# First attention layer: separate early-loaded copies of x for statistics and residual, value heads in column-alternating order, 20 tiles per loop turn

### What is the reference?

```python
x = x + attn_a(layernorm(x))
# in attn_a: second layernorm, qkv = xn @ w_qkv, rope on q and k, then per segment:
def step(carry, inp):
    mem, z = carry
    scores = einsum('bhnd,bhmd->bhnm', q_s, k_s) * SCALE          # causal mask
    sdpa = einsum('bhnm,bhmd->bhnd', softmax(scores), v_s)
    sq = elu1(qn_s)
    num = einsum('bhnk,bhkv->bhnv', sq, mem)
    den = einsum('bhnk,bhk->bhn', sq, z)[..., None]
    out = beta * num / (den + 1e-06) + (1.0 - beta) * sdpa         # beta = sigmoid(mem_beta)
    sk = elu1(kn_s)
    prev_v = einsum('bhnk,bhkv->bhnv', sk, mem) / einsum('bhnk,bhk->bhn', sk, z)[..., None]
    mem = mem + einsum('bhnk,bhnv->bhkv', sk, v_s - prev_v)
    z = z + sk.sum(axis=2)
# out of all segments @ w_out is what the residual is added to
```

### What was edited?

Three things are changed in layer a. The residual has a buffer of its own, `xres`, loaded behind the store of the tile four before; `xin` is reloaded as soon as the normalised tile has been made from it. The 16 value matmuls of a tile, which go by head, are ordered so that neighbours write opposite halves of the output partitions. The loop body holds 20 tiles (`SEGS = 5` segments of four groups) and is run 3 times in place of 15. Beside these, beta is applied in `read_num` in two small operations in place of three.

```diff
-            with eng.Fori(0, NSEG - 1) as s:
-                for g in range(NG):
-                    step(s * NG + g, g, s)
+            with eng.Fori(0, (NSEG - 1) // SEGS) as r:
+                for k in range(SEGS * NG):
+                    step(r * (SEGS * NG) + k, k % NG, r * SEGS + k // NG)
...
+            def load_residual(g, s):
+                sp.dma_start(xres[:, g, :], rows_of(x, g, s)).then_inc(s_xres[g], 16)
+
+            def reload(t, g, s):
+                sp.wait_ge(s_xhat, t + 1)
+                load(g, s + 1)
...
-            with sp.Fori(0, NSEG - 1) as s:
+            for g in range(NG):
+                load_residual(g, 0)
+            for g in range(NG):
+                reload(g, g, 0)
+            with sp.Fori(0, NSEG - 2) as s:
                 for g in range(NG):
-                    store(s * NG + g, g, s)
-                    load(g, s + 1)
+                    t = s * NG + g
+                    store(t, g, s)
+                    load_residual(g, s + 1)
+                    reload(t + NG, g, s + 1)
...
-                nc.vector.tensor_scalar(dq[:, 0, :].rearrange("p (b c) -> p b c", b=4), R[:, :, :, DA], 1e-6, None,
-                                        ALU.add).then_inc(s_dq, 1)
-                dve.wait_ge(s_dq, count(t, 3, 1))
+                by_bank = lambda ap: ap.rearrange("p (b c) -> p b c", b=4)
+                nc.vector.scalar_tensor_tensor(by_bank(dq[:, 0, :]), R[:, :, :, DA], 1e-6, by_bank(bexp[:]),
+                                               ALU.add, ALU.mult).then_inc(s_dq, 1)
+                dve.wait_ge(s_dq, count(t, 2, 1))
                 nc.vector.reciprocal(dq[:, 1, :], dq[:, 0, :]).then_inc(s_dq, 1)
-                dve.wait_ge(s_dq, count(t, 3, 2))
-                nc.vector.tensor_tensor(dq[:, 2, :], dq[:, 1, :], beta[:], ALU.mult).then_inc(s_dq, 1)
...
                 dve.wait_ge(s_y, count(t))
                 dve.wait_ge(s_st[g], s * 16 + 16)
-                nc.vector.tensor_tensor(xout[:, g, :], ps[:, OUT_BANK, 0:P], xin[:, g, :], ALU.add).then_inc(s_x1, 1)
+                dve.wait_ge(s_xres[g], s * 16 + 16)
+                nc.vector.tensor_tensor(xout[:, g, :], ps[:, OUT_BANK, 0:P], xres[:, g, :], ALU.add).then_inc(s_x1, 1)
...
                 pe.wait_ge(s_pT, count(t))
-                for h in range(HA):
-                    a, hp = h // HP, h % HP
+                for k in range(HA):
+                    hp, a = k // 2, k % 2
+                    h = a * HP + hp
                     rows = slice(DA * a, DA * (a + 1))
                     last = nc.tensor.matmul(ps[rows, ATTEND_BANK + hp // 4, P * (hp % 4):P * (hp % 4 + 1)], v[:, g, h * DA:(h + 1) * DA],
                                             pT[:, 2 * hp + a, :], start=False, stop=True, skip_group_check=True)
```

More of the change, by code:

```diff
@@ L46, in attn_a_layer @@
         xin = sb("a_xin", [P, NG, D])
+        xres = sb("a_xres", [P, NG, D])
         xout = sb("a_xout", [P, NG, D])
@@ L87, in attn_a_layer @@
         rdk = sb("a_rdk", [P, HA])
-        dq = sb("a_dq", [P, 3, HA])
+        dq = sb("a_dq", [P, 2, HA])
         pv_ = sb("a_prevv", [P, INNER])
@@ L96, in attn_a_layer @@
         s_x = [sem(f"a_x{g}") for g in range(NG)]
+        s_xres = [sem(f"a_xres{g}") for g in range(NG)]
         s_st = [sem(f"a_st{g}") for g in range(NG)]
@@ L139, in attn_a_layer @@
         AHEAD = 4
+        SEGS = 5
         def count(t, each=1, part=1):
@@ L204, in _ @@
                 load(g, 0)
-            with sp.Fori(0, NSEG - 1) as s:
-                for g in range(NG):
-                    store(s * NG + g, g, s)
-                    load(g, s + 1)
+            for g in range(NG):
[3 more added lines that the diff above has]
+            with sp.Fori(0, NSEG - 2) as s:
+                for g in range(NG):
+                    t = s * NG + g
+                    store(t, g, s)
+                    load_residual(g, s + 1)
+                    reload(t + NG, g, s + 1)
+            for g in range(NG):
+                store((NSEG - 2) * NG + g, g, NSEG - 2)
+                load_residual(g, NSEG - 1)
             for g in range(NG):
@@ L306, in read_num @@
                 dve.wait_ge(s_num, count(t))
-                nc.vector.tensor_scalar(dq[:, 0, :].rearrange("p (b c) -> p b c", b=4), R[:, :, :, DA], 1e-6, None,
-                                        ALU.add).then_inc(s_dq, 1)
-                dve.wait_ge(s_dq, count(t, 3, 1))
+                by_bank = lambda ap: ap.rearrange("p (b c) -> p b c", b=4)
+                nc.vector.scalar_tensor_tensor(by_bank(dq[:, 0, :]), R[:, :, :, DA], 1e-6, by_bank(bexp[:]),
+                                               ALU.add, ALU.mult).then_inc(s_dq, 1)
+                dve.wait_ge(s_dq, count(t, 2, 1))
                 nc.vector.reciprocal(dq[:, 1, :], dq[:, 0, :]).then_inc(s_dq, 1)
-                dve.wait_ge(s_dq, count(t, 3, 2))
-                nc.vector.tensor_tensor(dq[:, 2, :], dq[:, 1, :], beta[:], ALU.mult).then_inc(s_dq, 1)
-                dve.wait_ge(s_dq, count(t, 3, 3))
+                dve.wait_ge(s_dq, count(t, 2, 2))
                 for a in range(2):
                     last = nc.vector.tensor_tensor(on[:].rearrange("p (q j a d) -> p a q j d", q=2, a=2, d=DA)[:, a], R[:, 2 * a:2 * a + 2, :, 0:DA],
-                                                   dq[:, 2, a * HP:(a + 1) * HP].rearrange("p (q j) -> p q j", q=2).unsqueeze(3).broadcast_to([P, 2, HP // 2, DA]), ALU.mult)
+                                                   dq[:, 1, a * HP:(a + 1) * HP].rearrange("p (q j) -> p q j", q=2).unsqueeze(3).broadcast_to([P, 2, HP // 2, DA]), ALU.mult)
                 last.then_inc(s_on, 1)
```

### What did one profiled run look like?

The page is one execution under the profiler, slowest core; times in us unless marked ns, Lnnn a source line. Parts: engine busy times, 40 slices in busy tenths (PEclk is TensorE's granted clock), DMA queues, the critical chain, the costliest instruction groups (busy, mean ns, idle before and its releaser), DMA issues. The chain is left out here.

```text
span 3101.6 us, 102138 instructions
## 1 busy us (share of the span) xinstructions
PE 2599.0 (84%) x44065; PEld 1776.9 (57%) x44225; DVE 1978.5 (64%) x3530; ACT 1596.7 (51%) x2243; POOL 1053.4 (34%) x728
## 2 busy tenths in 40 slices
PE   5888888888888888888888748999999999999977
PEld 4666666666666666666666624555555555555543
DVE  4666666666666666666666547666666666666663
ACT  4544545544455454445445325555555555555554
POOL 5545545545454455445445311111111111111110
PEclk8999999999999999999999979999999999999998
DMA  1000000000000000000000030000000000000000
GB/s 35 8 8 8 8 8 7 7 8 8 8 8 6 8 8 8 8 7 7 8 8 8 5 93 8 19 18 18 18 18 18 18 18 18 18 18 18 18 12 8
DMA packets 58484, 42.84 MB, mean 14 GB/s; under 512 B 7419, under 2 KB 52006, under 8 KB 58150
## 3 DMA queue, kind: packets, MB, share of 16 engines
q1 hardware_dynamic: 58150, 37.49, 4.2%
HBM read 28.31 MB, written 8.39 MB: 12 GB/s over the span
## 5 line engine op out<-in xcount | busy, mean ns | idle before, releaser
L364 POOL TENSOR_TENSOR a_rc<-a_rc,a_rn 128x1024 f32<-128x1024 f32 x128 | 302.0, 2380 | 466.0 <-DVE a_rn L268 466.0
L1050 DVE TENSOR_REDUCE b_nm<-b_ps 128x2 f32<-128x1024 f32 (+6 forms) x432 | 394.6, 944 | 47.7 <-PE b_ps L1357 42.3
L1223 ACT ACTIVATE b_PT<-b_ps 128x512 f32<-128x512 f32 (+1 forms) x768 | 351.1, 531 | 66.3 <-PE b_ps L1401 65.1
L491 PE MATMUL a_ps<-a_wqkv,a_xnT 128*128 128x512 f32 x768 | 378.6, 631 | 0.5 <-ACT a_xnT L409 0.5
L441 ACT ACTIVATE a_sT<-a_ps 128x1024 f32<-128x1024 f32 x128 | 131.1, 1024 | 344.2 <-PE a_ps L479 344.2
L513 PE MATMUL a_ps<-a_mem,a_sT 64*32 64x65 f32 x16384 | 221.3, 238 | 63.2 <-issue 44.4
L322 DVE TENSOR_TENSOR a_mem<-a_ps,a_mem 128x1040 f32<-128x1040 f32 x128 | 158.4, 1237 | 154.9 <-PE a_ps L559 154.9
L513 PEld LDWEIGHTS a_ps<-a_mem,a_sT 64*32 64x32 f32 x16384 | 191.4, 111 | 99.1 <-issue 96.9
L1354 PE MATMUL b_ps<-b_KT,b_QT 128*128 128x256 bf16 (+3 forms) x992 | 220.9, 302 | 27.7 <-DVE b_nm L1050 18.3
L479 PE MATMUL a_ps<-a_idf,a_rc 128*128 128x128 f32 x1024 | 144.8, 289 | 118.0 <-DVE a_prevv L132 117.9
L1398 PE MATMUL b_ps<-b_QT,b_KT 128*128 128x128 bf16 (+3 forms) x960 | 219.9, 298 | 13.7 <-DVE b_nm L1050 13.3
(11 more groups left out here) (161 smaller groups left out, 5309.8 us busy)
## 6 DMA issues: line engine op xcount, KB each, us to landing
b_w<-in_L_ffn_w_dram SPq DMA_DIRECT2D x64, 256.0 KB, 3.0
a_xin<-in_L_attn_a_x_dram SPq DMA_DIRECT2D x64, 64.0 KB
x_dram<-a_xout SPq DMA_DIRECT2D x64, 64.0 KB
out_dram<-b_x SPq DMA_DIRECT2D x16, 256.0 KB, 2.3
a_wqkv<-in_L_attn_a_w_qkv_dram SPq DMA_DIRECT2D x4, 256.0 KB, 5.5
b_QT<-b_mT SPq DMA_DIRECT2D x64, 12.0 KB
a_wqkv<-in_L_attn_a_w_qkv_dram SPq DMA_DIRECT2D x1, 512.0 KB, 4.4
a_wout<-in_L_attn_a_w_out_dram SPq DMA_DIRECT2D x2, 256.0 KB, 4.1
```

Of the source, the lines that this page charges most:

```text
L364: nc.gpsimd.tensor_tensor(r, r, rn[:, i, :], ALU.add).then_inc((s_qr, s_kr)[i], 1)
L491: last = nc.tensor.matmul(ps[:, b0 + j, :], xnT[:], wq[:, c:c + 512], start=True, stop=True)
L1050: nc.vector.tensor_reduce(nm[:, 0, c, h:h + nh].rearrange("p (b h) -> p b h", b=banks), S, AX.X, ALU.max, negate=True).then_inc(s_Sc, 1)
L1223: nc.scalar.activation(PT[:, h // HG % 2, h % HG, PT_AT[k]:PT_AT[k] + w], ps[:, head_bank(n_), 0:w], ACT.Exp, scale=float(DB) ** -0.5).the ...
```

### What were the times without the change?

| what | value |
|---|---|
| time, median of 3 runs | 3100.44 us (3099.82 to 3101.08) |
| the profiled execution's own time | 3103.37 us |
| its span in the profile | 3101.6 us |
| PE (TensorE matmul) busy | 2599.0 us, 84% |
| DVE (VectorE) busy | 1978.5 us, 64% |
| ACT (ScalarE) busy | 1596.7 us, 51% |
| POOL (GpSimd) busy | 1053.4 us, 34% |
| stretch 300 to 1600 us, which is layer a alone: PE, DVE, ACT, POOL busy | 1088.85, 832.21, 650.75, 640.82 us of 1300 |
| same stretch: granted TensorE clock, DMA share, DMA rate | 0.96, 0.03, 8 GB/s |

### What did the forecast say?

The prediction took TensorE, by its own order of work, to bound layer a; gains of 130, 105 and 59 us sum to 294 us, less 10 to 30 us given back, for 2815 us, range 2750 to 2885.

### Faster or slower?

The edit saved 7.3% of the run time.

| | before | changed |
|---|---|---|
| time, median | 3100.76 us (3099.82 to 3105.97, 4 runs) | 2875.78 us (2866.93 to 2881.21, 4 runs) |
| ratio to before | | 0.9268, 95% interval 0.9238 to 0.9299 |
| span of the profiled execution | 3101.6 us | 2879.3 us |
| first to last scores group of layer a, in the trace | 45.34 to 1760.77 us | 45.85 to 1540.06 us |

The kernel became 225 us faster, 7.3%. Between the first and the last scores group of layer a the traces differ by 221 us, of 222 us in the span, so all of it came from layer a.

The account below looks back on a forecast made before the run.

Parts of the forecast that it names:

- The wait for x: Layer a: loading x four tiles early nearly removes VectorE's DMA wait and TensorE's 2.0 us division wait per tile, 130 us.
- The value matmuls: Layer a: alternating output halves lets value matmuls overlap in pairs, about 1.65 us a tile instead of 3.33, 105 us in all.
- The loop: Layer a's loop: twelve jumps fewer, at 4.9 us each, give 59 us.
- Straight code as the risk: Longer loop body: TensorE might wait for instructions as at a jump, 4.9 us in 64 tiles, costing 314 us, near 3120 us.
- The new wait for GpSimd: Layer a: GpSimd's rope sums and key features come close to the period; a new wait gives back 10 to 30 us.
- The shorter division by beta: Key read's division in layer a: frees VectorE but lies hardly on the path; no size given.

### Why was the prediction right in direction and mechanism, and too high in its sum?

Measured: 3100.76 us became 2875.78 us, ratio 0.9268 (0.9238 to 0.9299), 225 us faster. The prediction was 2815 us, 286 us faster, with a range from 2750 to 2885 us that holds the measurement near its upper end.

The main cause of the gain is that TensorE bounds the first attention layer and that its order of work was shortened in two places: the wait behind the late load of x, and the value matmuls. Undone one at a time in the changed kernel they cost 76 us (x loaded late: 2951.87 us) and 89 us (heads by half: 2965.05 us); the longer loop body is worth 29 us by the medians, 27 us by the ratios (4 tiles per turn: 2904.82 us). These add up to 194 of the 225 us. The rest belongs to no part alone: the parts act on one another, as told below, and the shorter division by beta was not undone by itself. A tile, below, is one of the 64 steps of the layer.

- The wait for x. Said: VectorE's 3 us for the DMA in each tile hold up the division of the key read, and TensorE's 2.0 us for that division go, 130 us in all. The mechanism was right. In the trace TensorE waited 117.9 us in layer a for the division, and nothing after; with x loaded late alone VectorE stood 128.9 us for the DMA in 44 tiles and TensorE 104.6 us for the division. But the time moved by 76 us. The wait had hidden another one: with x loaded late TensorE's gaps without a releaser in the memory reads sum to 73.1 us, with x loaded early to 116.4 us, by the same code.
- The value matmuls. Said: 105 us, from half of 3.33 us a tile. Alternating the halves of the output made 1.97 us of 3.33, a factor of 1.7 and not 2; 215.4 us fell to 129.0 us in the trace, and the old order alone cost 89 us. A term with the right cause, too high by 16 to 19 us. The Trainium skill, "TensorEngine Tiling (Array Packing)", section "Tiling Modes", says that the two tiles of a 128 x 64 split load weights and multiply independently of each other; the trace agrees as far as 1.7. What held back the rest was not tried.
- The loop. The step that failed is "Twelve loop jumps fewer, at 31.0 - 26.1 = 4.9 us each, give 59 us": it takes the jump for the only place where TensorE runs out of instructions. (Its price was no overestimate: over the trace a tile with a jump took 31.2 us and an undisturbed one 25.6 us, 5.6 us more.) Beside the other parts the longer body gave 27 to 29 us, alone on the kernel before 45 us (3103.79 to 3059.22 us). In each trace TensorE stops about 833 matmul records behind a jump, again some 126 records later, and then, in straight code, 1513 records after that, and so on. A turn of 20 tiles holds 13 or 14 such stops of over 1.2 us and a turn of 4 tiles two, so over the 60 looped tiles 12 jumps fewer cost 11 stops more. The jumps' idle time fell from 51.8 to 7.5 us, that of straight code (memory reads and transposes of the key features) rose from 67.4 to 125.7 us.
- The price of a gap. In the kernel before, the first gap of a pair stood in front of the wait for the division and shortened it (at 984 us a gap of 1.47 us, then 1.03 us of wait in place of some 2.0). A tile with a pair took 27.1 us on average among tiles of 25.6, so a pair cost 1.5 us. In the changed kernel it takes 27 us among tiles of 21.6, so 5.3 us, since that wait no longer covers part of it and the granted clock falls behind the gaps (0.78 of full speed in the stretch of one pair, so part of it at the lower level, 1.2 GHz and not 2.4, and 5.05 us where a projection takes 3.70). That is why the loop and the early load together gave less than their terms.
- Straight code as the risk. The prediction named instruction waits in straight code as the strongest way to the other side, at 4.9 us in every tile. The wait was the right one; it is 5.3 us in a tile with a pair, 3.2 us in one with a single gap, and 27 of the 64 tiles have one or the other, so it took back part of the gain and not all. The sum held nothing for it; that the range still holds the measurement, by 9 us, is owed to its width.
- The new wait for GpSimd. Said: 10 to 30 us given back, because its rope sums and key features come close to the tile period. It did not come: TensorE waited 8.0 us for the key features before and after. The term was wrong; that it moved the forecast toward the measurement was luck.
- The shorter division by beta. Said: hardly on the path. TensorE's wait for the result in layer a was 15.7 us before, 13.9 us with the loop part alone, and 3.8 us with x loaded late but the shorter division kept. So it took away some 11 us of wait, a small term that the sum lacked; what it is worth in time was not measured.

Shown: that the gaps go by TensorE's instruction count, that each ends when a packet of instructions has just landed (43 of 43 in the changed kernel, 1.20 to 1.58 us after the landing), and that taking the wait for x away uncovers them. Not shown: why these packets come late and others in time. No run removed the gaps, and the early load was not run alone on the kernel before.

### What carries over to other kernels?

A wait that goes away gives back only what nothing else was hiding in it: list every idle time on the bounding engine inside the same stretch, those without a releaser too, before the wait is entered at its full length. Count how often the bounding engine stands without a releaser per thousand of its instructions as well as per loop turn; where it also stops in straight code, a longer loop body trades one kind of stop for the other. Matmuls that fill half of the output partitions are cheap to reorder so that neighbours alternate; here that gave the most of the three, 89 us for three lines.

### What did the runs show of the hardware?

TensorE's stops in straight code were not expected. They lie 126 matmul records apart within a pair and 1513 between pairs, the same in kernels whose tiles take from 21.6 to 26 us. Late in a turn of 20 tiles the second stop moves: in the changed kernel, 1135 records after one stop (727.30 us) comes the next (772.63 us) and 378 records later another (791.85 us). All these distances are whole multiples of about 126: 1, 3, 9 and 12 times. Each matmul record has a weight load beside it (44065 and 44225 on the page), so the two stops of a pair are about 252 instructions apart. The Trainium skill, "Runtime: NRT & Kernel Launch", section "Instruction fetch mechanics", says that instructions come in blocks of 256, that crossing a block is mostly hidden, and that a taken branch to a target outside the blocks at hand stalls for the fetch, so that full unrolling is preferred. The distance inside a pair fits one block, and the jumps do stall (3.57 us at the jump of the changed kernel); the stops of 2.16 and 2.08 us in straight code are not hidden here, and the measurement decides.

The traces' DMA records say what TensorE stands for. Take the idle times of over 1.2 us without a releaser in layer a. In the changed kernel all 43 in straight code end 1.20 to 1.58 us after a packet of the instruction queue, 16 KB, has landed: the one that ends at 1118.12 us comes 1.38 us after a packet that ran from 1115.43 to 1116.74 us. The other five kernels have 176 more, all ending 1.21 to 1.60 us after such a packet, and the 36 jumps of all six end 1.81 to 2.07 us after one. Of 174 waits of that length with a named releaser only one ends so, and a random moment has such a packet 1.15 to 1.65 us behind it in about 9% of cases. So TensorE stands there until its next instructions have come. Why they come late at some multiples of 126 records and in time at the others is not shown.

A small operation of VectorE with two inputs from on-chip memory (SBUF) can stand for as long as GpSimd works. In the kernel before, the product with beta, 128 x 16, took 1.26 us, and the product of the same size in the softmax sum 0.18 us:

```profile
924.46 0.18 DVE L286 TENSOR_TENSOR a_prs<-a_pr,a_ombeta 128x16 f32<-128x16 f32 x1
...
933.73 1.26 DVE L312 TENSOR_TENSOR a_dq<-a_dq,a_beta 128x16 f32<-128x16 f32 x1
```

```profile
932.61 2.34 POOL L385 TENSOR_TENSOR a_u<-a_v,a_prevv 128x1024 f32<-128x1024 f32 x1
```

The first ran while GpSimd was idle; the second ended at 934.99 us, when GpSimd's own operation ended (934.95 us). In 58 of the 64 tiles of this trace GpSimd was at work during the product, and each time the product ended 0.03 to 0.13 us behind GpSimd's operation. The Trainium skill, "GPSIMD Engine Reference", section "Specifications", says that GpSimd's interfaces to the on-chip memory are shared with VectorE and contend with instructions that read two inputs from there; both rows agree with it. The change replaced this product by one whose first input comes from PSUM, and that one took 0.17 us, also in the 36 tiles in which GpSimd was at work meanwhile.
